# Blanking the last stage's buffers on GpSimd instead of ScalarE, and yielding inside the first convolution

**Trace summary.** How to read it: one execution, slowest core, us unless ns; L and a number is a source line. 1 busy time by engine, 2 the same in 40 slices (tenths; PEclk the granted TensorE clock), 3 DMA queues, 4 the chain that set the end, 5 groups by cost and what they waited for, 6 DMA issues and landing times.

```text
span 1566.3 us, 27789 instructions
## 1 busy us (share of the span) xinstructions
PE 1330.1 (85%) x11854; PEld 1099.3 (70%) x11854; DVE 974.3 (62%) x1777; ACT 654.8 (42%) x810; POOL 426.2 (27%) x405
## 2 busy tenths in 40 slices
PE   6889898898989999996799679778977958878775
PEld 6778788888878889995387458637755845546453
DVE  3675767857776446777464936666583645556573
ACT  6545555455543336652333235233414531423413
POOL 5141030310323735664034303702420330000000
PEclk9989999999999999998799889969989976978988
DMA  9271200111051207862002000200100030111000
GB/s 301 90 248 33 46 25 20 37 33 48 1 222 47 99 31 242 276 210 79 1 1 73 28 1 17 81 4 1 49 25 1 1 122 1 42 31 39 2 15 14
DMA packets 46138, 103.33 MB, mean 66 GB/s; under 512 B 4336, under 2 KB 26480, under 8 KB 45120
## 3 DMA queue, kind: packets, MB, share of 16 engines
q1 hardware_dynamic: 42944, 93.18, 18.1%
q0 software_dynamic: 3072, 8.39, 1.7%
HBM read 64.79 MB, written 36.77 MB: 65 GB/s over the span
## 4 chain that ended last, share of the span: by engine, by line
PE 69%; DVE 20%; ACT 7%; issue 2%; POOL 1%; DMA 0%; POOLq 0%; DVEq 0%; SPq 0%; ACTq 0%
PE ps L115 14%; PE ps L117 13%; PE ps L116 13%; PE ps L798 9%; DVE sm L1760 8%; PE ps L1202 4%; PE ps L1208 4%; PE ps L964 3%; PE ps L948 3%; DVE m L1749 3%; PE ps L1183 2%; ACT m L1378 2%; DVE r L1749 2%; PE ps L1318 1%; DVE m L1757 1%
## 5 line engine op out<-in xcount | busy, mean ns | idle before, releaser
L1378 ACT ACTIVATE m<-ps 128x1024 f32<-128x1024 f32 (+4 forms) x208 | 164.8, 811 | 278.9 <-PE ps L798 108.8
L1760 DVE TENSOR_REDUCE sm<-ps 128x8 f32<-128x2048 f32 (+1 forms) x128 | 194.0, 1535 | 40.8 <-PE ps L1183 34.1
L2403 POOL TENSOR_SCALAR sm<-sm 128x2 f32<-128x2 f32 x40 | 8.7, 219 | 724.1 <-DVE sm L1778 724.1
L1378 ACT ACTIVATE r<-ps 128x512 fp32r<-128x512 f32 (+1 forms) x159 | 100.4, 639 | 248.9 <-PE ps L798 145.8
L1749 DVE TENSOR_TENSOR r<-ps,r 128x512 fp32r<-128x512 f32 (+1 forms) x159 | 115.9, 739 | 137.8 <-ACT r L1378 137.1
L1626 ACT ACTIVATE m<-ps 128x2048 f32<-128x2048 f32 x64 | 119.6, 1877 | 149.0 <-PE ps L1202 149.0
L798 PE MATMUL ps<-cst,m 128*77 128x128 f32 (+1 forms) x1024 | 142.5, 281 | 34.0 <-DVE m L1749 13.3
L798 PEld LDWEIGHTS ps<-cst,m 128*77 128x77 f32 (+1 forms) x1024 | 115.9, 148 | 65.5 <-issue 19.3
L115 PE MATMUL ps<-r,w0h 128*128 128x256 f32 (+1 forms) x416 | 120.8, 290 | 16.4 <-DVE r L1749 12.1
L1183 PE MATMUL ps<-m 32*128 32x256 f32 x1024 | 98.2, 519 | 37.2 <-DVE sm L1760 27.0
L116 PE MATMUL ps<-r,w0h 128*128 128x256 f32 (+1 forms) x416 | 119.5, 287 | 0.0
(11 more groups left out here) (305 smaller groups left out, 3593.7 us busy)
## 6 DMA issues: line engine op xcount, KB each, us to landing
raw<-wu_dram SPq DMA_DIRECT2D x20, 768.0 KB, 5.6
keep_dram<-m SPq DMA_DIRECT2D x8, 768.0 KB, 3.5
m<-keep_dram SPq DMA_DIRECT2D x8, 768.0 KB, 5.2
xs_dram<-gsq SPq DMA_DIRECT2D x2, 2944.0 KB, 16.6
ys_dram<-m SPq DMA_DIRECT2D x23, 256.0 KB, 3.2
room<-wu_dram SPq DMA_DIRECT2D x7, 768.0 KB, 5.5
rt<-xs_dram SPq DMA_DIRECT2D x16, 256.0 KB, 3.9
w1raw<-w_dram SPq DMA_DIRECT2D x1, 3840.0 KB, 11.7
```

The source lines that it names most:

```text
L1378: return act.activation(o, i, ACT.Copy)
L1760: return dve.tensor_reduce(o, i, AX.X, op, **kw)
```

**Timings so far.**

| what | value |
|---|---|
| median of 3 executions | 1566.3 us (1559.36 to 1568.32) |
| the profiled execution: time, span | 1568.32 us, 1566.3 us |
| TensorE busy | 1330.1 us (85%) |
| VectorE (DVE) busy | 974.3 us (62%) |
| ScalarE (ACT) busy | 654.8 us (42%) |
| GpSimd (POOL) busy | 426.2 us (27%) |
| mean granted TensorE clock | 0.924 of full speed |
| granted TensorE clock, 1270 to 1300 us | 0.50 |
| TensorE busy, 1270 to 1275 us | 0.00 us |

**Computes.**

```python
    # first layer, mixer: the convolution
    xz = jnp.einsum('bld,ed->ble', x, W_in)
    xb, z = (xz[..., :d_inner], xz[..., d_inner:])
    xpad = jnp.pad(xb, ((0, 0), (d_conv - 1, 0), (0, 0)))
    xc = conv_b
    for k in range(d_conv):
        xc = xc + conv_w[:, k] * xpad[:, k:k + L, :]
    xc = _silu(xc)
    proj = jnp.einsum('bld,ed->ble', xc, W_xproj)
...
    # second layer, last part: 16 heads of 16 features
        q_n = q_pure / jnp.linalg.norm(q_pure, axis=-1, keepdims=True)
        qg_n = q_g / jnp.linalg.norm(q_g, axis=-1, keepdims=True)
        sim = (qg_n[None, None] * q_n).sum(-1).mean(-1)
        sim = (sim - sim.min()) / (sim.max() - sim.min())
        pos = sim > 0.9
        logits = jnp.einsum('bqhd,bkhd->bhqk', q * scale, k)
        x_pos = masked_attn(pos)
        x_neg = masked_attn(~pos)
```

**Change tried.** The blanking leaves ScalarE. GpSimd does it with memsets for both streams in one step of batch 7, between the last bias addition of `fq` and the powers; the signal "clean" moves with it, and ScalarE, TensorE and DVE wait for GpSimd's. In the first layer, batch 0's convolution gives up its turn after every second group, as those of the later batches do, in place of four empty steps after it; by the list of DVE's order, the first step of stream 1 then stands between its two halves.

```diff
--- before.py
+++ after.py
@@ -412,9 +412,9 @@
             st.q_pool = Signal(sem(f"q_pool{i}"), steps(["bias", "pow"], bs))
             st.nm_pool = Signal(sem(f"nm_pool{i}"), [("zero",)])
             st.f_pe = Signal(sem(f"f_pe{i}"), ffn_pe(bs))
-            st.f_act = Signal(sem(f"f_act{i}"), [("z",), ("clean",), *ffn_act(bs)])
+            st.f_act = Signal(sem(f"f_act{i}"), ffn_act(bs))
             st.f_dve = Signal(sem(f"f_dve{i}"), ffn_dve(bs))
-            st.f_pool = Signal(sem(f"f_pool{i}"), steps(["ve", "rs"], bs))
+            st.f_pool = Signal(sem(f"f_pool{i}"), [("z",), ("clean",), *steps(["ve", "rs"], bs)])
 
 
         def xT_of(st, phase):
@@ -1350,7 +1350,7 @@
             def early(st, b):
 
                 v, sig, act_, dve_ = f_views(st, b), st.f_pe, st.f_act, st.f_dve
-                pe.wait_ge(*st.f_act.at("clean"))
+                pe.wait_ge(*st.f_pool.at("clean"))
                 pe.wait_ge(*dve_.at(b, "f"))
                 turn_heads(bank(st, 3), v, 0, [0, 1], [0, 1]).then_inc(sig.up(b, "tqa"), 1)
                 yield
@@ -1653,37 +1653,16 @@
                 project_out(st, b, v, sig, pe_)
                 yield
 
-            def wipe(o, i):
-                return act.activation(o, i, ACT.Copy, scale=0.0)
-
-            def room_of_last(st):
-                last_x1(act)
-                v, sig = f_views(st, st.i), st.f_act
-                wipe(v.QK[:, :, :, 16:32], ones[:, 0:16].unsqueeze(1).unsqueeze(1).to_broadcast([P, 2, 32, 16])).then_inc(sig.up("z"), 1)
-                for va in v.vas:
-                    wipe(va[:, :, :, 17:32], ones[:, 0:15].unsqueeze(1).unsqueeze(1).to_broadcast([P, 2, 16, 15]))
-                    copy(va[:, :, :, 16:17], ones[:, 0:1].unsqueeze(1).unsqueeze(1).to_broadcast([P, 2, 16, 1]))
-                for o, f in ((v.qx, wipe), (v.nx, wipe), (v.ox_, copy)):
-                    f(o, ones.rearrange("p (c n) -> p c n", c=4))
-                act.wait_ge(*sig.at("z"))
-                for c in range(4):
-                    z = copy(v.QK[:, :, 16 + 4 * c:20 + 4 * c, 16 + c:17 + c], ones[:, 0:1].unsqueeze(1).unsqueeze(1).to_broadcast([P, 2, 4, 1]))
-                z.then_inc(sig.up("clean"), 1)
-
             def fq(st, b):
                 sig, pe_ = st.q_act, st.q_pe
                 act.wait_ge(*st.x_dve[1].at(b, "ln"))
                 turned_x(st, b, xT_of(st, 3)[0], pe_, sig)
                 qkv = k2(st.m[3][:, 2560:4096])
                 yield
-                if b == B - 1:
-                    room_of_last(streams[0])
                 act.wait_ge(*pe_.at(b, "qkv"))
                 for j in range(2):
                     copy(qkv[:, j, 0:512], bank(st, 2 + j)).then_inc(sig.up(b, f"c{j}"), 1)
                 copy(qkv[:, :, 512:768], k2(bank(st, 1))).then_inc(sig.up(b, "c2"), 1)
-                if b == B - 1:
-                    room_of_last(streams[1])
                 yield
 
             def second(st):
@@ -1726,6 +1705,7 @@
 
             def early(st, b):
                 v, sig, pe_ = f_views(st, b), st.f_act, st.f_pe
+                act.wait_ge(*st.f_pool.at("clean"))
                 act.wait_ge(*pe_.at(b, "tqa"))
                 copy(v.qT[:, 0:2, :], bank(st, 3).rearrange("p (c n) -> p c n", c=2)).then_inc(sig.up(b, "Tqa"), 1)
                 yield
@@ -1809,10 +1789,8 @@
                         for c in (2 * h, 2 * h + 1):
                             dve.wait_ge(*sig.at(b, f"cv{k + 1}{c}"))
                             stt(v.xc[:, c, :], v.xb[:, c, k:k + 256], v.cv[:, c, k:k + 1], v.xc[:, c, :], ALU.mult, ALU.add).then_inc(sig.up(b, f"cv{k}{c}"), 1)
-                        if k != 1 and b:
+                        if k != 1:
                             yield
-                if b == 0:
-                    yield from pause(4)
                 for h in range(2):
                     dve.wait_ge(*act_.at(b, f"xr{h}"))
                     tt(v.xr[1][:, 2 * h:2 * h + 2], v.xc[:, 2 * h:2 * h + 2], v.xr[0][:, 2 * h:2 * h + 2].bitcast(F32), ALU.subtract).then_inc(sig.up(b, f"xr{h}"), 1)
@@ -2268,7 +2246,7 @@
                 v, sig, pe_ = f_views(st, b), st.f_dve, st.f_pe
                 vraw = v.raw[:, :, 512:768].rearrange("p j (h n) -> p j h n", h=16)
                 dve.wait_ge(d_raw[st.i], 16 * (b // 2 + 1))
-                dve.wait_ge(*st.f_act.at("clean"))
+                dve.wait_ge(*st.f_pool.at("clean"))
                 if b >= 2:
                     dve.wait_ge(*pe_.at(b - 2, "xt"))
                 dve.tensor_copy(v.QK[:, :, :, 0:16], v.raw[:, :, 0:512].rearrange("p j (h n) -> p j h n", h=32)).then_inc(sig.up(b, "q"), 1)
@@ -2560,6 +2538,22 @@
                     z = pool.memset(v.QK[:, :, 16 + 4 * c:20 + 4 * c, 16 + c:17 + c], 1.0)
                 z.then_inc(sig.up(b, "z"), 1)
 
+            def room_of_last():
+                last_x1(pool)
+                for st in streams:
+                    v, sig = f_views(st, st.i), st.f_pool
+                    pool.memset(v.QK[:, :, :, 16:32], 0.0).then_inc(sig.up("z"), 1)
+                    for va in v.vas:
+                        pool.memset(va[:, :, :, 17:32], 0.0)
+                        pool.memset(va[:, :, :, 16:17], 1.0)
+                    pool.memset(v.qx, 0.0)
+                    pool.memset(v.nx, 0.0)
+                    pool.memset(v.ox_, 1.0)
+                    pool.wait_ge(*sig.at("z"))
+                    for c in range(4):
+                        z = pool.memset(v.QK[:, :, 16 + 4 * c:20 + 4 * c, 16 + c:17 + c], 1.0)
+                    z.then_inc(sig.up("clean"), 1)
+
             def fq(st, b):
                 sig = st.q_pool
                 qq = k2(st.sm[:, 32:64])
@@ -2569,6 +2563,8 @@
                 pool.wait_ge(*st.x_dve[1].at(b, "ln"))
                 add_bias(st, b, part(w1f, P1F, "fb"), st.q_pe, sig)
                 yield
+                if b == B - 1:
+                    room_of_last()
                 yield
                 pool.wait_ge(*st.q_dve.at(b, "gq"))
                 pool.tensor_tensor(qq, qq, k2(mhalf), ALU.pow).then_inc(sig.up(b, "pow"), 1)
```

**Estimate beforehand.** The prediction took the late end to be bound by GpSimd's two powers, with neither TensorE nor ScalarE setting it. It summed 1566.3 + 4.1 (late memsets) + 0.5 (early split) = 1570.9 us, range 1562 to 1579.

**After the run.** Run time went up by 0.84%.

| | before | after |
|---|---|---|
| median | 1567.34 us (5 runs, 1559.36 to 1569.83) | 1579.57 us (5 runs, 1577.66 to 1580.72) |
| ratio to before | | 1.0084, 95% interval 1.0064 to 1.0104 |
| span of the profiled execution | 1566.3 us | 1577.9 us |
| mean granted TensorE clock | 0.924 | 0.926 |

The kernel became slower by 12.2 us. The expected 1570.9 us and its range up to 1579 were missed. The ratio is not the quotient of the two medians, which is 1.0078: the record has 22 executions of the kernel after, from 1573.75 to 1585.03 us. By the ratio the loss is 13.2 us (10.0 to 16.3).

What follows compares the result with a forecast made beforehand.

Steps and rivals of the forecast that it cites:

- DVE is idle there, so its 3.2 us fit: First layer: half of batch 0's convolution moves from 22 to 33.5 us, behind DVE's wait for batch 1's input, costing 3.2 us.
- The split ends near 41.4: Kernel start: GpSimd's 2240-column split, 7.18 us, starts at about 34.2 instead of 22.78; TensorE wants it at 40.84.
- the early part: First layer: moving half of batch 0's convolution behind DVE's wait for batch 1's input adds some 0.5 us in all.
- The 0.5 us: Kernel start: the loss from GpSimd's late 2240-column split ending near 41.4, where TensorE wants it at 40.84.
- The memsets ahead of the powers: Around 1262 to 1277 us: GpSimd's blanking, 5.2 to 6.5 us, delays both powers; 3.5 to 4.7 us more, say 4.1.
- Taking the blanking from ScalarE should give nothing: Late part: no gain, as ScalarE still waited 0.69 us for TensorE and the second stream's blanking came behind its last copies.
- The strongest way to a slower time: GpSimd's memsets run slower beside DVE's work and the late split holds back the next ones: 10 us in all, 1576 us.
- The sum: Whole kernel: 1566.3 us plus 4.1 for the late part and 0.5 for the early one, giving 1570.9 us.

**Why the prediction was wrong.**

**The main cause.** GpSimd's three large weight splits, each a `tensor_tensor` of two SBUF operands, moved with the wait that starts them from 22.8 us to 34.5 us, onto the second half of the convolution, and held DVE's two-input instructions: six of them took 13.56 us instead of 2.46. ScalarE waited 10.40 us for the second half, TensorE stood idle for 7.33 us, and then worked at a granted clock of 0.71 instead of 1.00 through the next 9.9 us, 2.6 us more than before. With only the yields inside the first convolution, and the blanking left on ScalarE, the kernel took 1577.84 us against 1564.75 before; with the same yields and the splits started ahead of the second half it took 1565.76. Those two kernels have the same DVE order and differ in one wait of GpSimd, and TensorE waited for no split in the first of them, so the overlap is the cause. The overlap costs by what it holds: with the convolution in one go and the same splits started at 33.7 us, three other DVE instructions were held and GpSimd's first bias addition came 4.2 us late, yet the whole kernel showed no loss (1566.09 us, ratio 1.0000, 0.9968 to 1.0032). Why it did not is open.

**"DVE is idle there, so its 3.2 us fit."** The forecast put the moved half of the convolution into an idle gap of DVE, at its old price of 3.2 us. This step failed. DVE's idle time of 7.69 us up to 32.79 and 3.77 us behind it was read rightly, and so was the new start of GpSimd's split of 2240 columns: 34.2 forecast, 34.49 measured. But both facts were put side by side without asking whether the two engines can work at once. The forecast looked for the cost only where TensorE waits for the split; TensorE waited for what ScalarE makes of the convolution. The half convolution, with its two `tensor_scalar` instructions, took 33.68 to 47.89 us, 14.2 us, not 3.2.

**The hint that was in the rows.** The split's 7.18 us were taken as its price. The two splits of 2048 columns in the same trace took 4.60 and 4.55 us, 2.2 ns a column, so 2240 columns should take 5.0 us. The missing 2.2 us are just the overlap with DVE's six instructions, 22.78 to 25.03 us. There GpSimd lost and DVE was undisturbed, so only the loser's duration showed the contention. The Trainium skill, page "SBUF — State Buffer", section "Who interferes with whom", says that a VectorE instruction with two SBUF inputs contends with a GpSimd instruction that reads SBUF, not with one that only writes it, and that the later one blocks fully. The traces agree on what contends: 5.21 us beside a split, and 0.47 us beside the memset at 46.75 us. They agree on the blocking for each instruction that was held; which of the two engines is held they leave open, as the last part shows. The same section says that `tensor_scalar` can contend when it runs in a two-port mode; with the same yields and the splits started early one took 3.64 us instead of 0.41 and ended 0.15 us after a memset of GpSimd, so it did contend; that it ran in such a mode is not shown.

**"The split ends near 41.4."** The forecast let the late split end 0.5 us after TensorE wants it, and took that as the cost of the early part. It ended at 39.65, as it was now the winner, and TensorE did not wait for it. The 0.5 us were the wrong term: the early part measured 10.25 us by GpSimd's first bias addition, 102.33 us before and 112.58 us after.

**The memsets ahead of the powers.** The forecast had GpSimd's new memsets delay its two powers at the end of the stage ahead of the last attention. That was right in mechanism, and both sizes came out a little below their ranges. 5.2 to 6.5 us of memsets were forecast and 1274.98 - 1270.01 = 4.97 us measured; 3.5 to 4.7 us more on the path were forecast (its own terms give 3.3 to 4.6) and 3.04 us measured, 2.64 us with the shorter pair of powers. With only the blanking moved the kernel took 1571.30 us, ratio 1.0029 (1.0004 to 1.0053).

**"Taking the blanking from ScalarE should give nothing."** Right: its wait for TensorE ahead of batch 7's copies grew from 0.69 us to 3.83 us.

**The strongest way to a slower time.** The forecast's way to a time beyond half a per cent slower named 1576 us, for slow memsets beside DVE and later splits held back. The memsets were not slowed (0.95 us for 1024 columns, as elsewhere). The direction was right and the cause another: DVE was held, not GpSimd.

**The sum.** 10.25 us at the start and 2.64 us at the powers make 12.9 us; 12.2 us were measured by the medians and 13.2 by the ratio. Within the profiled executions the path between is not constant: the loss stood at 13.6 us at the first bias addition of the second layer (720.73 before, 734.30 after) and at 6.6 us at the last one (1262.10, 1268.66). Nearly all of these 7.0 us were made good in two stretches that the change does not touch, at a higher granted clock (the last part has their rows), so the agreement to 1 us is partly luck. With only the yields, in a profiled execution of 1574.70 us, the loss stood at 12.9 us and 4.8 us at the same two places. The medians carry the result.

**What to carry to other kernels.**

Before moving an instruction into an idle gap of one engine, look at what the engine that can hold it does in that gap (here GpSimd's SBUF reads against DVE's two-input instructions), and at what the moved instruction's signals start: here a wait on the moved piece dragged 12 us of GpSimd reads onto it. A duration that is larger than its form's usual price per column can be the sign of a lost contention, as the split's 7.18 us for 5.0 was here, and after a reorder the winner can change. If the order must change, put the release of the other engine's work on something else; one changed wait took the kernel from 1577.84 us to 1565.76 us here, against 1564.75 before the change.

**What the runs showed of the hardware that was not expected.**

Who wins is not read off the start times. In the kernel before, the split of 2240 columns showed its start 0.17 us after the first of six DVE instructions (22.78 and 22.61) and was held through all six; after the change it was 0.16 us (34.49 and 34.33), and the split went ahead of the second. Each outcome came back in another kernel, with lags of 0.16 and 0.17 us: 7.21 us for the split with only the blanking moved, 5.20 us with only the yields. What decides is open; it was not tried. Once the splits were in front, each of the three held exactly one DVE instruction and the next split was ahead of the one after.

A stretch with the same instructions differs by 3 to 4 us between executions, at another granted clock of TensorE. From the second bias addition of the second layer to the third, the table by stretches gives before, and then after (length, busy us and instructions of PE, PEld, DVE, ACT, POOL, then granted clock, DMA share, GB/s):

```profile
727.90:800.90 73.00, 52.15 (x510) 34.87 (x511) 41.11 (x63) 22.56 (x18) 9.72 (x15) 0.81 0.03 10
```

```profile
741.40:811.10 69.70, 50.39 (x511) 33.00 (x512) 41.34 (x63) 22.63 (x18) 9.77 (x15) 0.85 0.04 11
```

The counts agree to one instruction, and the stretch took 73.00 us at a granted clock of 0.81 and 69.70 us at 0.85. The next stretch of the kind took 69.70 us at 0.83 before and 66.00 us at 0.87 after:

```profile
870.90:940.60 69.70, 50.85 (x506) 34.36 (x506) 40.12 (x62) 20.34 (x15) 9.51 (x15) 0.83 0.04 11
```

```profile
881.10:947.10 66.00, 47.89 (x507) 31.74 (x506) 40.30 (x62) 20.34 (x15) 9.53 (x15) 0.87 0.04 11
```

Neither part of the change acts there, so a difference of a few microseconds is to be looked for in its own stage, and not in the ends of two profiled executions.
